# The FFN's inner values are transposed by DMA as int16 instead of on TensorE

### What is the reference?

```python
def _weight_quant(w):      # values -1, 0, 1 times a scale
    scale = 1.0 / jnp.clip(jnp.mean(jnp.abs(w)), 1e-05)
    return jnp.clip(jnp.round(w * scale), -1.0, 1.0) / scale

def _act_quant(x):         # integers -127 to 127, one scale per row
    scale = 127.0 / jnp.clip(jnp.max(jnp.abs(x), axis=-1, keepdims=True), 1e-05)
    return jnp.clip(jnp.round(x * scale), -128.0, 127.0) / scale

def _bitlinear(x, w):
    return jnp.einsum('bsi,oi->bso', _act_quant(x), _weight_quant(w))

gate = jax.nn.silu(_bitlinear(x, w_gate))
up = _bitlinear(x, w_up)
return _bitlinear(gate * up, w_down)
```

### Which lines change?

The rounding on ScalarE now writes int16 values into the first half of each group's own bytes in H. The SyncE queue, which also issues the loads, issues one DMA transpose for each group of 1,024 columns, from H to xh, as int16. VectorE then converts xh from int16 to bf16 in place. TensorE's transposes, their PSUM banks and the copies out of PSUM are gone, and the down product alternates between two pairs of PSUM banks. The order of the rounding, of the conversions and of the loads is changed with it.

```diff
@@ -228,7 +228,6 @@
 
     psum = nc.alloc_psum_tensor("psum", [128, 4096], F32).ap()
     pb = [psum[:, 512 * i:512 * i + 512] for i in range(8)]
-    pd = psum[:, 2048:3072]
 
     es = ExitStack()
 
@@ -1424,7 +1423,8 @@
     slab_round = sem("slab_round")
     slab_clip = sem("slab_clip")
     xqf_in = [sem("xqf_in%d" % i) for i in range(4)]
-    ht_mm = sem("ht_mm")
+    h_turned = [[sem("h_turned%d_%d" % (i, g)) for g in range(4)]
+                for i in range(2)]
     ht_evac = sem("ht_evac")
     g_mm = sem("g_mm")
     u_mm = sem("u_mm")
@@ -1447,7 +1447,11 @@
 
     def down_banks(k):
 
-        return psum[:, 0:1024] if k >= NT - GRP and k % 2 == 0 else pd
+        return psum[:, 2048 + 1024 * (k % 2):3072 + 1024 * (k % 2)]
+
+    def h_ints(t, g):
+
+        return H[:, t % 4, 1024 * g:1024 * g + 1024].bitcast(I16)[:, 0:1024]
 
     def ht_no(t, g):
 
@@ -1471,17 +1475,39 @@
             e.dma_start(out=slab[:, n % NFS, :],
                         in_=gu_piece(idx)).then_inc(slab_in[n % NFS], 16)
         e.wait_ge(slab_clip, 64)
-        for k in range(NT):
-            t = k + 4
-            if t < NT:
-                e.wait_ge(u_mm, gu_no(k, 7) + 1)
-                e.dma_start(out=XQ[:, t % 4, :, :].rearrange(
-                    "p a n -> p (a n)"),
-                    in_=xq_scr[t, :, :]).then_inc(xqf_in[t % 4], 16)
-            if k >= GRP:
-                load_atl(k - GRP)
-        for k in range(NT - GRP, NT):
-            load_atl(k)
+
+        def load_xq(t):
+            e.wait_ge(u_mm, gu_no(t - 4, 7) + 1)
+            e.dma_start(out=XQ[:, t % 4, :, :].rearrange(
+                "p a n -> p (a n)"),
+                in_=xq_scr[t, :, :]).then_inc(xqf_in[t % 4], 16)
+
+        def turn_h(t):
+            if t >= 2:
+                e.wait_ge(d_mm, t - 1)
+            for g in range(4):
+                e.wait_ge(hround, 4 * t + g + 1)
+                e.dma_start_transpose(
+                    out=xh[:, t % 2, 8 * g:8 * g + 8, :].bitcast(I16),
+                    in_=h_ints(t, g)).then_inc(h_turned[t % 2][g], 16)
+
+        load_xq(4)
+        load_xq(5)
+        turn_h(0)
+        load_xq(6)
+        turn_h(1)
+        load_xq(7)
+        for t in range(GRP, NT):
+            if t + 4 < NT:
+                load_xq(t + 4)
+            load_atl(t - GRP)
+            turn_h(t - 2)
+        load_atl(NT - 4)
+        turn_h(NT - 2)
+        load_atl(NT - 3)
+        turn_h(NT - 1)
+        load_atl(NT - 2)
+        load_atl(NT - 1)
 
     def act_ffn(e):
         def round_slab(idx):
@@ -1501,13 +1527,13 @@
                          func=AFT.Silu,
                          scale=gsc[:, t:t + 1]).then_inc(silu_ready, 1)
 
-        def round_h(t):
-            e.wait_ge(hs_ready, t + 1)
-            for g in range(4):
-                hp = H[:, t % 4, 1024 * g:1024 * g + 1024]
-                e.activation(out=hp, in_=hp, func=AFT.Copy,
-                             scale=sh_t[:, t % 8:t % 8 + 1],
-                             bias=C_H).then_inc(hround, 1)
+        def round_h(t, g):
+            if g == 0:
+                e.wait_ge(hs_ready, t + 1)
+            e.activation(out=h_ints(t, g),
+                         in_=H[:, t % 4, 1024 * g:1024 * g + 1024],
+                         func=AFT.Copy, scale=sh_t[:, t % 8:t % 8 + 1]
+                         ).then_inc(hround, 1)
 
         for nt in range(8):
             for t in range(GRP):
@@ -1515,14 +1541,21 @@
                 if nt < 6:
                     for q in range(2 * t, 2 * t + 2):
                         round_slab(8 * nt + EARLY + q)
-        for t in range(GRP):
-            round_h(t)
+                if nt == 7 and t >= 1:
+                    n = 2 * (t - 1)
+                    round_h(n // 4, n % 4)
+                    round_h(n // 4, n % 4 + 1)
         for t in range(GRP, NT):
             for nt in range(8):
                 silu(t, nt)
-                if nt == 1 and t > GRP:
-                    round_h(t - 1)
-        round_h(NT - 1)
+                if t == GRP and nt < 5:
+                    n = 6 + 2 * nt
+                    round_h(n // 4, n % 4)
+                    round_h(n // 4, n % 4 + 1)
+                if t > GRP and 1 <= nt < 5:
+                    round_h(t - 1, nt - 1)
+        for g in range(4):
+            round_h(NT - 1, g)
 
     def dve_ffn(e):
         def clip_slab(idx):
@@ -1535,19 +1568,16 @@
                 ).then_inc(slab_clip, 1)
 
         def evac_h(t, g):
-            n = ht_no(t, g)
-            e.wait_ge(ht_mm, n + 1)
-            if g == 0 and t >= 2:
-                e.wait_ge(d_mm, t - 1)
-            e.tensor_scalar(
-                out=xh[:, t % 2, 8 * g:8 * g + 8, :].rearrange(
-                    "p a n -> p (a n)"),
-                in0=pb[6 + n % 2].bitcast(F16), scalar1=H_OFF, scalar2=None,
-                op0=Alu.subtract).then_inc(ht_evac, 1)
+            e.wait_ge(h_turned[t % 2][g], 16 * (t // 2 + 1))
+            xp = xh[:, t % 2, 8 * g:8 * g + 8, :].rearrange(
+                "p a n -> p (a n)")
+            e.tensor_copy(xp, xp.bitcast(I16)).then_inc(ht_evac, 1)
 
         def gated(t, nt):
             i = gu_no(t, nt)
             hp = H[:, t % 4, 512 * nt:512 * nt + 512]
+            if t >= GRP and nt % 2 == 0:
+                e.wait_ge(h_turned[t % 2][nt // 2], 16 * (t // 2 - 1))
             e.wait_ge(silu_ready, i + 1)
             e.wait_ge(u_mm, i + 1)
             e.scalar_tensor_tensor(
@@ -1589,37 +1619,26 @@
                 if nt < 6:
                     for q in range(2 * t, 2 * t + 2):
                         clip_slab(8 * nt + EARLY + q)
-        for t in range(GRP):
-            scales(t)
+                if nt == 7:
+                    scales(t)
         for t in range(GRP, NT):
-            for g in range(4):
-                evac_h(t - GRP, g)
             for nt in range(8):
                 gated(t, nt)
                 if nt == 0 and t > GRP:
                     final(t - GRP - 1)
+                if t == GRP and nt < 4:
+                    evac_h(0, nt)
+                if nt >= 4:
+                    evac_h(t - 3, nt - 4)
             scales(t)
-        for k in range(NT - GRP, NT):
+        for k in range(NT - 3, NT):
+            final(k - 2)
             for g in range(4):
                 evac_h(k, g)
-            final(k - 1)
+        final(NT - 2)
         final(NT - 1)
 
     def pe_ffn(e):
-        def h_tr(t, g):
-            n = ht_no(t, g)
-            e.wait_ge(hround, 4 * t + g + 1)
-            if n >= 2:
-                e.wait_ge(ht_evac, n - 1)
-            bank = pb[6 + n % 2].bitcast(F16)
-            halves = H[:, t % 4, :].bitcast(F16).rearrange(
-                "p (n two) -> p n two", two=2)
-            for c in range(8):
-                j = 1024 * g + 128 * c
-                inst = e.transpose(bank[:, 128 * c:128 * c + 128],
-                                   halves[:, j:j + 128, 0], identh[:, :])
-            inst.then_inc(ht_mm, 1)
-
         def gate_up(t, nt):
             i = gu_no(t, nt)
             if i >= 2:
@@ -1639,12 +1658,8 @@
         def down(k):
             bank = down_banks(k)
             e.wait_ge(ht_evac, ht_no(k, 3) + 1)
-            if k == NT - GRP:
-                e.wait_ge(silu_ready, 8 * NT)
-            elif k > NT - GRP:
+            if k >= 2:
                 e.wait_ge(fin_done, k - 1)
-            elif k >= 1:
-                e.wait_ge(fin_done, k)
             for kc in range(32):
                 e.matmul(bank[:, 0:512], xh[:, k % 2, kc, :],
                          WD[:, kc, 0:512],
@@ -1661,21 +1676,12 @@
                     e.wait_ge(xqf_in[t], 16)
                 gate_up(t, nt)
         for t in range(GRP, NT):
-            h_tr(t - GRP, 0)
-            h_tr(t - GRP, 1)
             e.wait_ge(xqf_in[t % 4], 16 * (t // 4 + 1))
-            gate_up(t, 0)
-            h_tr(t - GRP, 2)
-            h_tr(t - GRP, 3)
-            for nt in range(1, 8):
+            for nt in range(8):
                 gate_up(t, nt)
-            if t < NT - 1:
-                down(t - GRP)
+            down(t - GRP)
         for k in range(NT - GRP, NT):
-            for g in range(4):
-                h_tr(k, g)
-            down(k - 1)
-        down(NT - 1)
+            down(k)
 
     def pool_ffn(e):
         e.wait_ge(outb_ready, 16)
```

### Where does the old version spend its time?

How to read it: one execution, slowest core, us unless ns; L and a number is a source line. 1 busy time by engine, 2 the same in 40 slices (tenths; PEclk the granted TensorE clock), 3 DMA queues, 4 the chain that set the end, 5 groups by cost and what they waited for, 6 DMA issues and landing times.

```text
span 1326.1 us, 24310 instructions; the slowest of 8 cores (1316.2 to 1326.1 us)
## 1 busy us (share of the span) xinstructions
PE 1117.3 (84%) x8674; PEld 632.5 (48%) x8708; DVE 702.8 (53%) x1364; ACT 589.0 (44%) x961; POOL 181.2 (14%) x166
## 2 busy tenths in 40 slices
PE   0515868888988888748998899999999999999897
PEld 0213556666666666523444344444444444444443
DVE  4576667778878777745764333343333433343320
ACT  0739447767767666566975222122212221222100
POOL 1187002112112112110000000000000010000011
PEclk9757979999999999878998899999999999999999
DMA  9996297687779686369960001010101010000011
GB/s 206 209 261 217 86 220 259 231 253 231 224 207 262 217 250 191 113 225 270 298 207 32 24 17 40 25 40 17 40 24 41 17 56 1 32 33 32 17 64 64
DMA packets 54869, 174.12 MB, mean 131 GB/s; under 512 B 6496, under 2 KB 8800, under 8 KB 54752
## 3 DMA queue, kind: packets, MB, share of 16 engines
q1 hardware_dynamic: 43632, 145.31, 35.8%
q0 software_dynamic: 11120, 27.27, 8.5%
HBM read 162.07 MB, written 20.97 MB: 138 GB/s over the span
## 4 chain that ended last, share of the span: by engine, by line
PE 68%; DVE 10%; DMA 8%; issue 6%; ACT 5%; SPq 2%; DVEq 1%; POOL 0%; ACTq 0%; PEldq 0%; PEld 0%; POOLq 0%
PE psum L1631 14%; PE psum L1633 14%; PE psum L1652 8%; PE psum L1649 8%; PE psum L304 7%; PE psum L1020 4%; PE psum L312 4%; DMA slab<-wu_l 3%; PE psum L1619 2%; DMA xq_scr<-xqt 2%; DMA xb<-x_own 1%; DMA slab<-wg_l 1%; SPq L404 1%; PE psum L902 1%; ACT slab L1492 1%
## 5 line engine op out<-in xcount | busy, mean ns | idle before, releaser
L1631 PE MATMUL psum<-WG,XQ 128*128 128x512 fp8e4 x1024 | 393.6, 384 | 17.2 <-DVE H L1553 16.7
L1633 PE MATMUL psum<-WU,XQ 128*128 128x512 fp8e4 x1024 | 393.4, 384 | 0.0
L1500 ACT ACTIVATE sg_sb<-psum,gsc 128x512 f32<-128x512 f32 x128 | 87.1, 681 | 411.2 <-PE psum L1631 411.1
L1649 PE MATMUL psum<-WD,xh 128*128 128x512 fp8e4 x512 | 194.6, 380 | 0.0
L1652 PE MATMUL psum<-WD,xh 128*128 128x512 fp8e4 x512 | 194.5, 380 | 0.0
L1553 DVE SCALAR_TENSOR_TENSOR H<-psum,usc,sg_sb 128x512 f32<-128x512 f32 x128 | 95.8, 749 | 172.5 <-ACT sg_sb L1500 172.2
L1631 PEld LDWEIGHTS psum<-WG,XQ 128*128 128x128 bf16 x1024 | 101.4, 99 | 143.0 <-issue 29.5
L304 PE MATMUL psum<-XN,Wqkv 128*128 128x128 bf16 x2112 | 134.8, 224 | 28.2 <-DVE lsf L1239 26.0
L1633 PEld LDWEIGHTS psum<-WU,XQ 128*128 128x128 bf16 x1024 | 101.3, 99 | 119.6 <-issue 5.8
L304 PEld LDWEIGHTS psum<-XN,Wqkv 128*128 128x128 bf16 x2112 | 126.1, 101 | 32.0 <-issue 32.0
L1542 DVE TENSOR_SCALAR xh<-psum 128x1024 bf16<-128x1024 f16 x64 | 41.4, 686 | 159.9 <-PE psum L1619 159.8
(11 more groups left out here) (197 smaller groups left out, 1483.8 us busy)
## 6 DMA issues: line engine op xcount, KB each, us to landing
slabA<-wd_l SPq DMA_DIRECT2D x36, 512.0 KB, 6.8
slabA<-wu_l SPq DMA_DIRECT2D x27, 512.0 KB, 8.0
slab<-wg_l SPq DMA_DIRECT2D x24, 512.0 KB, 7.1
slab<-wu_l SPq DMA_DIRECT2D x24, 512.0 KB, 6.0
slabA<-wg_l SPq DMA_DIRECT2D x21, 512.0 KB, 7.2
slabB<-wd_l SPq DMA_DIRECT2D x19, 512.0 KB, 7.4
xb<-x_own SPq DMA_DIRECT2D x16, 512.0 KB, 28.4
xb<-x_other SPq DMA_DIRECT2D x16, 512.0 KB, 6.3
```

Source lines behind the costliest of these rows:

```text
L1500: e.activation(out=sg_sb[:, i % 2, :], in_=pb[i % 2][:, :], func=AFT.Silu, scale=gsc[:, t:t + 1]).then_inc(silu_ready, 1)
L1631: gi = e.matmul(bg[:, :], XQ[:, t % 4, kk, :], WG[:, nt, kk, :], start=(kk == 0), stop=(kk == 7))
L1633: ui = e.matmul(bu[:, :], XQ[:, t % 4, kk, :], WU[:, nt, kk, :], start=(kk == 0), stop=(kk == 7))
L1649: e.matmul(bank[:, 0:512], xh[:, k % 2, kc, :], WD[:, kc, 0:512], start=(kc == 0), stop=(kc == 31))
```

### What were the times without the change?

| what | value |
|---|---|
| median of 3 runs | 1325.8 us (1324.92 to 1329.78) |
| profiled execution, its own time | 1327.75 us |
| span of its slowest core (core 4) | 1326.1 us |
| spans of the 8 cores | 1316.2 to 1326.1 us |
| TensorE busy | 1117.3 us, 84% |
| VectorE / ScalarE / GpSimd busy | 702.8 / 589.0 / 181.2 us |
| TensorE busy from 760 to 1233 us, granted clock | 473.00 us, 1.00 |
| TensorE busy from 720 to 760 us, granted clock | 34.02 us, 0.89 |
| DMA share from 760 to 1233 us | 0.08 |

### Did it help?

The edit saved 3.9% of the run time.

| what | before | after |
|---|---|---|
| median of 4 executions | 1327.25 us (1324.92 to 1329.78) | 1276.93 us (1274.11 to 1298.52) |
| profiled execution, its own time | 1327.75 us | 1274.11 us |
| span of its slowest core | 1326.1 us | 1272.6 us |
| TensorE busy | 1117.3 us, 84% | 1082.5 us, 85% |
| instructions of the slowest core | 24310 | 23369 |

The kernel is faster: the ratio is 0.9607, with a 95% interval of 0.9587 to 0.9626, so 49.6 to 54.8 us of 1327.25 go. In some executions the cores of one die had a lower clock than the others; apart from the medians and ranges of this table they are in no ratio or comparison here (of after the one of 1298.52 us, and three of the four of the second experiment).

The account below looks back on a forecast made before the run. TensorE was taken as the bound from 760 us to the end of the gate and up products. Gains of 23 + 15 + 2 + 17 = 57 us, less 5 us of new waits, gave 1274 us, range 1262 to 1318.

Parts of the forecast that it names:

- TensorE bounds the body, so what is taken from it shortens the kernel: From 760 us to the end of gate and up products TensorE is busy 473.00 of 473 us; each instruction removed shortens the kernel.
- 23 us for the transposes of the body: From 760 us to the end of gate and up products, the 353 recorded TensorE transposes, 23.27 us, go.
- 15 us and 2 at half clock for the start of tile 4, by spreading the rounding: At 712.72 to 734.59 TensorE waits for ScalarE's rounding block; spreading it gains 15 us, plus 2 at half clock behind.
- 17 us in the tail: After the gate and up products, gaps before down products go: 6.3 + 10.2 us, and about 1 at half clock.
- Four DMA transposes take 12 to 16 us, and the tail waits 5 us: A tile's four 256 KB DMA transposes: hidden in the body, 5 us of new waits in the tail behind 13.8 us products.
- The way to slower, 10.5 us for one transpose: Four take 42 us; tail waits 85 us, first tiles about 20; time near 1370 us; slower given chance 0.17.

Follow-up runs that it names:

- the second experiment: Kernel before with tiles 0 to 3's rounding spread and the tail's TensorE transposes put between the down product's matmuls; 1299.5 us in a single execution.

### Why was the prediction right, and which of its sizes were off?

The main cause of the result is that TensorE, which bounds the kernel from tile 4 to the end, no longer transposes: 1.79 us a tile (the tile period fell from 43.23 to 41.44 us), 28.6 us for 16 tiles of the 54.0 us by which the two profiled executions differ from the last gated piece of tile 3 (VectorE's product of silu and up) to the end. The other 25.3 us came from the order of the work. TensorE stood idle for 17.9 us of them in the trace of the kernel before, 10.6 us at the start of tile 4 and 7.3 us in the tail, and most of the rest is work at the lower of its two clock levels, 1.2 GHz, behind these waits (granted clock 0.85 from 700 to 745 us, 1.00 in the kernel after). With the rounding spread and the tail's transposes put inside the down products, but everything still transposed on TensorE, the stretch from the last gated piece of tile 3 to the end took 587.1 us, against 612.4 before and 558.4 after.

Point by point:

- **TensorE bounds the body, so what is taken from it shortens the kernel.** Right. TensorE was busy 473.00 of 473 us before, and 452.00 of 452 us in the window after.
- **23 us for the transposes of the body.** Too large: 11 tiles at 1.79 us are 19.7 us. The term was read as busy time of the transposes alone (23.27 us, 353 of them, 66 ns each). That sum counts for the last one of each run of transposes its whole 219 ns, though the next product is already running: the product below starts 0.89 us after the transposes, which are counted with 1.06. The distance from tile to tile gives 56 ns each.

```profile
724.10 1.06 PE L1619 MATMUL psum<-identh,H 128*128 128x128 f16 x16
724.99 0.38 PE L1631 MATMUL psum<-WG,XQ 128*128 128x512 fp8e4 x1
```

- **15 us and 2 at half clock for the start of tile 4, by spreading the rounding.** The size is right: 17.0 us, with the 1.79 us of the transposes that stood in that stretch. The 15 us were read as waiting, though; TensorE was idle for 10.6 us of them, and the rest was 32 transposes and products at the lower clock. With the rounding spread and the transposes still on TensorE the kernel took 1314.12 us instead of 1327.5, ratio 0.9897 (0.9862 to 0.9933), and 15.2 us fewer from the last gated piece of tile 3 to the end.
- **17 us in the tail.** Right: 92.2 us became 74.9, which is 17.3. Of it 7.2 us are transposes of four tiles; the other 10.1 us are 7.3 us of waits on their copies out of PSUM and the slower work behind them.
- **Four DMA transposes take 12 to 16 us, and the tail waits 5 us.** Too slow. From the first issue to the start of the last conversion they took 8.9, 10.4 and 10.0 us for the three tiles of the tail, and a down product of 13.8 us hides them. With the DMA transposes of tiles 2 to 15 left out the kernel took 1275.54 us and spent the same 74.9 us in the tail, so the cost was none. The Trainium skill, "Advanced Engine Details and Errata", section "X-Bar Transpose (TRN2)", expects transposing DMAs to be as fast as plain ones. By this trace a transpose of 256 KB landed in 3.2 us and a plain load of 256 KB in 2.7, near it but not equal.
- **The way to slower, 10.5 us for one transpose.** It did not come about: 3.2 us at the median, 6.4 at most. With every DMA transpose done twice the kernel took 1281.68 us, 6.5 us more by the ratios; the tail grew by 6.1 us and the body by nothing. That bears out where the room was put: a whole down product in the tail, and more in the body. The Trainium skill, "VectorE: DVE Perf Modes", section "The three transpose paths", has 1309 ns for one 128x128 block (bf16) through the DMA and 390 ns on TensorE; an estimate by it for 32 blocks one after the other is 42 us. Here a tile's 32 blocks took 8.9 to 10.4 us by DMA, 0.28 to 0.32 us a block, and 56 ns a block in TensorE's stream, so the measured time is far below either figure multiplied by the blocks.

The forecast was 57 - 5 = 52 us of gain, which is 1274 us. By the ratio the kernel gained 52.2 us (49.6 to 54.8), and the traces give 54.0. That the total came so near is in part luck, since the two wrong sizes had opposite signs: 3.3 us too much gain in the body, and 5 us of waits that did not come. The 54.0 us of the traces lie inside the interval of the ratio, so nothing is left over that is clear of noise. What varies is the time ahead of tile 4: the last piece of tile 3 starts between 703.6 and 713.7 us on the eight cores before, and between 700.0 and 714.2 after. In both kernels 40% or more of the chain that ended last is loads of the gate and up weights there (from 596 us to about 713).

### What carries over to other kernels?

When one engine is full, count what an instruction costs there by the period of the loop with and without it, not by its busy time, which counts the overlapped end of pipelined work. Split the gain of a change that also reorders work: here 25 of 54 us came from the order and could be had with the old transposes. In this kernel the DMA transposes between two on-chip buffers were free because a tile's group, issued when one product had freed the buffer, landed (8.9 to 10.4 us) before the next product ended (13.8 us); the place to check is the tail, where there is no other work, and the queue on which later loads stand behind it.

### What did the runs show of the hardware?

- A DMA transpose of 128x1024 int16 (256 KB) took the SyncE queue about 1.3 us to issue (1.26 us at the median, 1.22 to 3.27) and landed 3.2 us after its issue at the median. It travelled as small packets: 64 of them brought 67,584 packets under 512 B. With four of them every 41.4 us the DMA share of the body was 0.23, and 0.09 with them left out.
- VectorE converts 128x1024 from int16 to bf16 in SBUF, in place, in 417 ns; its copy of the same size out of PSUM (fp16 to bf16, with a subtraction) took 682 ns.
- When an accumulating down product was interrupted by transposes into another bank, it cost no more than the transposes themselves: eight took 0.45 us, and the distance of two final sums was 15.60 us, which is 13.81 + 1.79.
